# Feed-forward planes handled in pairs, two residual buffers, small products side by side, a new order: a one-core vision block on Trainium2

### Which function is being tuned?

```python
def act_quant(x):
    scale = 127.0 / jnp.clip(jnp.max(jnp.abs(x), axis=-1, keepdims=True), 1e-05)
    return jnp.clip(jnp.round(x * scale), -128, 127) / scale
...
h = bit_linear(x, w1)                    # 256 -> 1024, x and w quantised
h = depthwise_conv1d(h.transpose(0, 2, 1), conv_w, conv_b)   # 3 taps over the tokens
h = jax.nn.silu(h.transpose(0, 2, 1))
return bit_linear(h, w2)                 # 1024 -> 256, h quantised by its largest size per token
...
h = _layernorm(h + _L0_attn_ref(h, ...), axis=-1)
h = _layernorm(h + _L0_ffn_ref(h, ...), axis=-1)
```

### What was edited?

- `silu`, `ab`, `big`, `ys` and `yr` handle two planes in one instruction; the planes are centred, convolved and activated in place in `y` (the two-plane ring `cv` is gone). The largest sizes are kept for two planes in `tops`, and one more maximum, `bf`, joins them.
- The residual `h1` has two buffers, used in turn; the result is formed in them (`res` is gone).
- `xb` gives four products of 256 columns on 32 rows each, instead of two of 512, for each half of the contraction; `mg` reads them with weights laid out between zeros. The two decay products (`w2`) use 64 rows each and go to two banks. `fs` makes two products of 512 columns instead of four of 256.
- Nine products of 512 columns on zeros run on TensorE before the first real one.
- The order is a new list, and the banks are a written list in place of the rule.

```diff
+NWARM = 9
+ZEROED = 4
...
 ORDER = """
...
-silu2.0 n0.1 ab2.0 tu4.0 silu3.0 big2.0 tu5.0 ab3.0 ov1.1 tu6.0 c4.0 big3.0 z0.2 pw1.1 c5.0 conv4.0 eg0.1 n1.1 silu4.0 tu7.0 conv5.0 c6.0 t0.1 t1.1
...
+conv1.0 u7.0 ea.1 tu3.0 eu7.0 at.1 c3.0 conv2.0 tu4.0 eat.1 z0.2 sb.1 conv3.0 sa.1 silu1.0 tu5.0 emg1.1 tu6.0 o0.1 pmg1.1 c4.0 c5.0 conv4.0 pmg0.1
...
-            own = (5, 6, 7) if job[0] in "usfq" or job == "mx" or job[:2] == "tu" else (0, 1, 2, 3, 4)
-            b = min((b for b in own if free[b] < n), key=lambda b: free[b])
+            b = int(next(digits))
...
-        h1 = sb("h1", [P, NT, D])
+        h1s = [sb(f"h1_{n}", [P, NT, D]) for n in range(2)]
...
-        cv = sb("cv", [P, 2, CH])
-        ymax = sb("ymax", [P, CH])
+        tops = sb("tops", [P, 2, CH])
...
+            pe.wait_ge(zeroed, 1)
+            for _ in range(NWARM):
+                nc.tensor.matmul(ps("z0", 0)[:, :], zerob[:, :], zerob[:, :].unsqueeze(1).to_broadcast([P, NT, P]), start=True, stop=True)
...
             def xb(it):
 
+                c = TILES[it] * P // 2
                 pe.wait_ge(*last_made("x", it))
                 begin("xb", it)
                 for j in range(2):
-                    for rows in (slice(0, 32), slice(32, 64)):
-                        last = nc.tensor.matmul(ps("xb", it)[rows, 0:TILES[it] * P], w("wx1", j)[:, P:160], xmix[:, j, 0:TILES[it] * P], start=(j == 0), stop=(j == 1))
+                    for q in range(4):
+                        part = q % 2
+                        last = nc.tensor.matmul(ps("xb", it)[32 * q:32 * q + 32, 0:c], w("wx1", j)[:, P:160], xmix[:, j, part * c:(part + 1) * c],
+                                                start=(j == 0), stop=(j == 1))
...
+            def mug(j, it):
+
+                c, rows = TILES[it] * P // 2, slice(64 * j, 64 * j + 64)
+                pe.wait_ge(*made("exb", it))
+                begin(f"mg{j}", it)
+                for part in range(2):
+                    last = nc.tensor.matmul(ps(f"mg{j}", it)[:, part * c:(part + 1) * c], wx2b_sb[rows, part, j * P:(j + 1) * P], xpb[rows, 0:c], start=True, stop=True)
...
             def w2(it):
...
-                    last = nc.tensor.matmul(ps("w2", it)[:, part * c:(part + 1) * c], (w("ww2"), ww2b)[part][:, :], wh[:, 0:c], start=True, stop=True)
+                    begin(f"wd{part}", it)
+                for part in range(2):
+                    rows = slice(64 * part, 64 * part + 64)
+                    last = nc.tensor.matmul(ps(f"wd{part}", it)[:, 0:c], (w("ww2"), ww2b)[part][rows, :], wh[rows, 0:c], start=True, stop=True)
...
-                for n in range(TILES[it]):
-                    last = nc.tensor.matmul(ps(f"f{n // 2}", it)[:, (n % 2) * D:(n % 2 + 1) * D], lessw[:, :], colsum[:, :], start=(n % 2 == 0), stop=False)
+                for half in range(halves(it)):
+                    last = nc.tensor.matmul(ps(f"f{half}", it)[:, :], lessw[:, :], colsum[:, :].unsqueeze(1).to_broadcast([P, 2, D]), start=True, stop=False)
...
-            def silu(m, it):
...
-                nc.scalar.activation(y[:, m, 0:c], cv[:, m % 2, 0:c], ACT.Silu).then_inc(made(f"silu{m}", it)[0], 1)
...
+            def silu(two, it):
+
+                planes = y[:, 2 * two:2 * two + 2, 0:TILES[it] * P]
+                for m in (2 * two, 2 * two + 1):
+                    act.wait_ge(*made(f"conv{m}", it))
+                nc.scalar.activation(planes, planes, ACT.Silu).then_inc(made(f"silu{two}", it)[0], 1)
...
+            def yr(two, it):
+                act.wait_ge(*made(f"ys{two}", it))
+                planes = y[:, 2 * two:2 * two + 2, 0:TILES[it] * P]
+                nc.scalar.activation(planes, planes, ACT.Copy, bias=TO_WHOLE).then_inc(made(f"yr{two}", it)[0], 1)
...
+                nc.vector.tensor_tensor(tops[:, :, 0:c], tops[:, :, 0:c], sizes[:, :, 0:c], ALU.max).then_inc(made(f"big{two}", it)[0], 1)
+
+            def largest_of_two(it):
+                c = TILES[it] * P
+                dve.wait_ge(*made("big3", it))
+                nc.vector.tensor_tensor(tops[:, 0, 0:c], tops[:, 0, 0:c], tops[:, 1, 0:c], ALU.max).then_inc(made("bf", it)[0], 1)
...
-            def ys(m, it):
+            def ys(two, it):
...
+                nc.vector.tensor_tensor(planes, planes, S2[:, 0:c].unsqueeze(1).to_broadcast([P, 2, c]), ALU.mult).then_inc(made(f"ys{two}", it)[0], 1)
...
             def ef(half, it):
-                if it:
-                    dve.wait_ge(out_done, out_of(it - 1))
...
-                    last = nc.vector.scalar_tensor_tensor(out=res[:, n, :], in0=ps(job, it)[:, q * D:(q + 1) * D], scalar=inv2[:, n:n + 1],
+                    last = nc.vector.scalar_tensor_tensor(out=h1[:, n, :], in0=ps(job, it)[:, q * D:(q + 1) * D], scalar=inv2[:, n:n + 1],
```

More of the change, by code:

```diff
@@ new lines @@
+emk1.0 pmw1.0 emk0.0 emw0.0 pmk0.0 z1.1 ws.0 pmw0.0 pmk1.0 mrv1.0 ez1.1 ez0.1 mrv0.0 k.0 emr1.0 emr0.0 pmr1.0 emv1.0 w1.0 emv0.0 pmr0.0 mgg.0 ew1.0
+pmv0.0 ek.0 w2.0 emg0.0 r.0 pmv1.0 ew2.0 emg1.0 pmg0.0 h1.1 er.0 pmg1.0 ed.0 za0.2 eh1.1 sp.0 kda.0 g0.0 kdb.0 v1.0 a0.0 ev1.0 kdc.0 wp.0 eg0.0 a1.0
+g1.0 kdd.0 a2.0 wq.0 v0.0 a3.0 ev0.0 h0.1 ea.0 at.0 za1.2 eat.0 eh0.1 sb.0 sa.0 cp.0 d0.1 o0.0 x0.1 d1.1 o1.0 x1.1 eo0.0 eg1.0 ov0.0 pw0.0 xa.1 eo1.0
+cs.0 ov1.0 n0.0 pw1.0 xb.1 exa.1 mwk0.1 exb.1 n1.0 emw0.1 mrv0.1 emk0.1 pmw0.1 t0.0 t1.0 pmk0.1 z1.2 et1.0 et0.0 yg1.0 emr0.1 yg0.0 mwk1.1 ez1.2
@@ new lines @@
+pmr1.3 ef1.1 qt0.2 eqt1.2 w2.3 eqt0.2 ef0.1 k.3 pmr0.3 ew2.3 emv0.3 bs1.1 pmv1.3 r.3 ek.3 bs0.1 pmv0.3 u0.2 er.3 rr0.1 u1.2 ed.3 u2.2 sp.3 eu0.2 u3.2
+eu1.2 u4.2 nd0.1 kda.3 u5.2 fin0.1 v1.3 eu2.2 eu3.2 u6.2 eu4.2 kdb.3 tu0.2 ev1.3 v0.3 eu5.2 eu6.2 c0.2 kdc.3 u7.2 tu1.2 tu2.2 c1.2 a0.3 c2.2 kdd.3
+a1.3 ev0.3 a2.3 eu7.2 conv0.2 a3.3 tu3.2 ea.3 conv1.2 tu4.2 c3.2 at.3 c4.2 conv2.2 tu5.2 eat.3 tu6.2 sb.3 sa.3 emg1.3 silu0.2 o1.3 conv3.2 pmg1.3
+pmg0.3 conv4.2 o0.3 eo1.3 c5.2 rr1.1 ov1.3 ab0.2 conv5.2 tu7.2 pw1.3 g0.3 eo0.3 c6.2 ov0.3 silu1.2 n1.3 pw0.3 g1.3 conv6.2 ab1.2 c7.2 big1.2 silu2.2
@@ new lines @@
+eg0.3 n0.3 ab2.2 conv7.2 t0.3 t1.3 eg1.3 yh.3 big2.2 et1.3 et0.3 yg1.3 silu3.2 yg0.3 ab3.2 nd1.1 y0.3 fin1.1 big3.2 y1.3 bf.2 l0.3 mx.2 l1.3 lr0.3
+nb0.3 emx.2 lr1.3 ln0.3 sc2.2 nb1.3 am0.3 s2.2 fs.2 es2.2 ln1.3 ys0.2 ys1.2 yr0.2 ys2.2 fa0.2 yr1.2 fa1.2 ys3.2 fa2.2 yr2.2 fa3.2 am1.3 fa4.2 yr3.2
+fa5.2 xq0.3 fa6.2 xq1.3 qt0.3 fa7.2 eqt0.3 qt1.3 ef0.2 eqt1.3 u0.3 ef1.2 u1.3 eu0.3 u2.3 bs1.2 eu1.3 u3.3 eu2.3 u4.3 bs0.2 eu3.3 rr1.2 eu4.3 tu0.3
+rr0.2 u5.3 c0.3 tu1.3 eu5.3 conv0.3 u6.3 tu2.3 c1.3 tu3.3 c2.3 conv1.3 u7.3 eu6.3 eu7.3 conv2.3 c3.3 tu4.3 tu5.3 c4.3 conv3.3 tu6.3 silu0.3 tu7.3
@@ L82 @@
+conv4.3 c5.3 silu1.3 conv5.3 c6.3 ab1.3 conv6.3 ab0.3 c7.3 big1.3 silu2.3 conv7.3 ab2.3 big2.3 silu3.3 nd0.2 ab3.3 big3.3 bf.3 mx.3 emx.3 sc2.3 nd1.2
+s2.3 fs.3 es2.3 ys0.3 ys1.3 yr0.3 ys2.3 fa0.3 yr1.3 fa1.3 ys3.3 fa2.3 yr2.3 fa3.3 fa4.3 yr3.3 fa5.3 fin1.2 fa6.3 fa7.3 fin0.2 ef0.3 bs0.3 ef1.3 rr0.3
+nd0.3 bs1.3 fin0.3 rr1.3 nd1.3 fin1.3
 """.split()
@@ L131 @@
 EMPTIES |= {f"u{m}": f"eu{m}" for m in range(NM)} | {f"tu{m}": f"conv{m}" for m in range(NM)}
-BEGINS = {"a0": ["a"], "yh": ["y0", "y1"], "fs": ["f0", "f1"], "za0": ["z0"], "za1": ["z1"]}
+BEGINS = {"a0": ["a"], "w2": ["wd0", "wd1"], "yh": ["y0", "y1"], "fs": ["f0", "f1"], "za0": ["z0"], "za1": ["z1"]}
+BANKS = """
+01234501340101432504135204135214131452142154224135245214536217463475637567324572361405243027650762402342342304670342304576347620537234657042
+1034567210567213502415340534765347265034726305420713524167356476345763456743756437
+"""
 def banks():
-    place = {stage: n for n, stage in enumerate(LISTED)}
-    free = {b: -1 for b in range(8)}
+    digits = iter("".join(BANKS.split()))
     held, bank, before = {}, {}, {}
-    for n, (name, it) in enumerate(LISTED):
+    for name, it in LISTED:
         for job in BEGINS.get(name, [name] if name in EMPTIES and name not in ("y0", "y1", "z0", "z1") else []):
@@ L334, in _ @@
                 sp.dma_start(attw_sb[:, a:b], attw[:, a:b]).then_inc(w_att, 16)
-            for j in range(2):
-                sp.dma_start(wx2b_sb[32 * j:32 * j + 32, :], wx2b).then_inc(w_att, 16)
+            sp.wait_ge(zeroed, ZEROED)
+            for q in range(4):
+                sp.dma_start(wx2b_sb[32 * q:32 * q + 32, q % 2, :], wx2b).then_inc(w_att, 16)
             load(1, 1)
@@ L347, in _ @@
                     store(int(name[-1]), it)
-            sp.wait_ge(out_done, out_of(NPC - 1))
+            for it in (NPC - 2, NPC - 1):
+                sp.wait_ge(out_done[it % 2], out_of(it))
         @block.tensor
         def _(pe):
+            pe.wait_ge(zeroed, 1)
+            for _ in range(NWARM):
+                nc.tensor.matmul(ps("z0", 0)[:, :], zerob[:, :], zerob[:, :].unsqueeze(1).to_broadcast([P, NT, P]), start=True, stop=True)
             def begin(job, it):
@@ L397, in xb @@
                 for j in range(2):
-                    for rows in (slice(0, 32), slice(32, 64)):
```

(92 more changed lines are left out.)

92 lines of the change are left out of this document (34 added, 58 removed).

### What did one profiled run look like?

One profiled execution on the slowest core, in us unless ns is written; L12 is line 12 of the kernel. 1 busy time (PEld: TensorE's weight loads), 2 busy tenths in 40 slices (PEclk: granted clock), 3 DMA queues, 4 the chain that ended last, 5 costly groups with the idle time before them and its releaser, 6 DMA issues.

```text
span 307.9 us, 4123 instructions
## 1 busy us (share of the span) xinstructions
PE 261.3 (85%) x1262; PEld 149.2 (48%) x1262; DVE 237.1 (77%) x472; ACT 194.6 (63%) x331; POOL 78.4 (25%) x72
## 2 busy tenths in 40 slices
PE   3989999999999999998999999999999565744470
PEld 1433346475653754663455656644547444323250
DVE  0015799979697399899997898999989996479564
ACT  1022063532386998573988996548799866899562
POOL 1000870037713022008701320187007110100001
PEclk9999999999999999999999999999999998775565
DMA  7588003200000001500010000000000010000101
GB/s 216 176 297 365 0 2 102 89 16 0 1 2 0 2 0 14 192 2 0 1 68 2 0 3 0 2 0 2 0 2 1 0 71 0 0 0 0 69 2 68
DMA packets 5093, 13.61 MB, mean 44 GB/s; under 512 B 720, under 2 KB 2000, under 8 KB 4688
## 3 DMA queue, kind: packets, MB, share of 16 engines
q1 hardware_dynamic: 3776, 12.06, 11.2%
q10 hardware_dynamic: 1296, 1.29, 1.3%
HBM read 11.25 MB, written 2.10 MB: 43 GB/s over the span
## 4 chain that ended last, share of the span: by engine, by line
PE 48%; DVE 21%; issue 16%; ACT 7%; POOL 5%; DMA 1%; ACTq 0%; POOLq 0%; DVEq 0%
PE bank L363 14%; PE bank L376 10%; PE bank L523 4%; PE bank L552 4%; PE bank L583 3%; POOL mix L1099 3%; DVE mix L874 2%; PE bank L451 2%; PE bank L491 2%; DVE cv L1021 2%; POOL ostd L1109 2%; PE bank L399 2%; ACT cv L770 2%; PE bank L561 1%; DMA tokw_sb<-in_tokw 1%
## 5 line engine op out<-in xcount | busy, mean ns | idle before, releaser
L1099 POOL TENSOR_TENSOR mix<-mix,h 128x512 f32<-128x512 f32 x40 | 51.2, 1302 | 78.1 <-DVE mix L874 78.1
L376 PE MATMUL bank<-xT,tokw_sb 128*128 128x512 f32 x96 | 46.0, 628 | 5.1 <-DMA tokw_sb<-in_tokw 5.1
L1116 POOL TENSOR_TENSOR rs<-mv,cst 128x2 f32<-128x2 f32 x16 | 12.6, 787 | 103.6 <-DVE mv L975 103.1
L1021 DVE SCALAR_TENSOR_TENSOR cv<-bank,col,cv 128x480 f32<-128x480 f32 x32 | 22.8, 713 | 13.2 <-ACT cv L770 13.2
L874 DVE SCALAR_TENSOR_TENSOR mix<-bank,col,delta 128x512 f32<-128x512 f32 x40 | 28.2, 743 | 5.2 <-PE bank L363 5.2
L376 PEld LDWEIGHTS bank<-xT,tokw_sb 128*128 128x128 f32 x96 | 18.6, 201 | 27.5 <-issue 20.5
L363 PE MATMUL bank<-mix,attw_sb 128*128 128x512 f32 x64 | 30.1, 601 | 0.2 <-POOL mix L1099 0.2
L770 ACT ACTIVATE cv<-bank,col 128x512 f32<-128x512 f32 x32 | 24.5, 775 | 2.3 <-PE bank L561 1.2
L1109 POOL TENSOR_TENSOR ostd<-ovar,cst 128x8 f32<-128x8 f32 x8 | 13.9, 1736 | 43.5 <-DVE ovar L952 43.3
L561 PE MATMUL bank<-cst,ut 128*128 128x128 f32 x128 | 20.0, 296 | 4.6 <-ACT ut L625 2.5
L1024 DVE SCALAR_TENSOR_TENSOR cv<-bank,col,cv 128x480 f32<-128x480 f32 x32 | 23.0, 718 | 1.1
(11 more groups left out here) (123 smaller groups left out, 475.3 us busy)
## 6 DMA issues: line engine op xcount, KB each, us to landing
xT<-in_x SPq DMA_DIRECT2D x6, 768.0 KB, 4.3
y<-in_ffw SPq DMA_DIRECT2D x2, 1024.0 KB, 9.2
out_dram<-res SPq DMA_DIRECT2D x8, 256.0 KB, 2.1
xT<-in_x SPq DMA_DIRECT2D x6, 256.0 KB, 6.1
attw_sb<-in_attw SPq DMA_DIRECT2D x1, 1088.0 KB, 6.5
tokw_sb<-in_tokw ACTq DMA_DIRECT2D x6, 128.0 KB, 6.3
tokw_sb<-in_tokw ACTq DMA_DIRECT2D x1, 256.0 KB, 7.3
cst<-in_consts ACTq DMA_DIRECT2D x1, 210.0 KB, 7.0
```

What stands on the lines that cost most here:

```text
L376: last = nc.tensor.matmul(ps(f"z{j}", it)[:, 0:c], tokw_sb[:, t, j * P:(j + 1) * P], xT[:, t, 0:c], start=(t == 0), stop=(t == KT - 1))
L1021: nc.vector.scalar_tensor_tensor(out=c3[:, :, 1:L], in0=u3[:, :, 0:L - 1], scalar=col[:, c:c + 1], in1=c3[:, :, 1:L], op0=ALU.mult, op1=AL ...
L1099: nc.gpsimd.tensor_tensor(mix[:, n, 0:c], mix[:, n, 0:c], h0s[it % 2][:, j, 0:c], ALU.add).then_inc(made(f"pm{name}{j}", it)[0], 1)
```

### What were the times without the change?

| | |
|---|---|
| time, median of 3 runs | 312.19 us (311.67 to 312.2) |
| profiled execution: time, span | 310.0 us, 307.9 us |
| TensorE matmul busy | 261.3 us, 85% |
| VectorE busy | 237.1 us, 77% |
| ScalarE busy | 194.6 us, 63% |
| GpSimd busy | 78.4 us, 25% |
| mean granted TensorE clock | 0.939 |

### What happened to the run time?

| | before | after |
|---|---|---|
| time, median | 312.09 us (311.67 to 312.2) | 302.78 us (301.56 to 303.39) |
| profiled span | 307.9 us | 300.4 us |
| TensorE, VectorE, ScalarE busy | 261.3, 237.1, 194.6 us | 258.8, 233.4, 183.9 us |

The account below looks back on a forecast made before the run. TensorE was taken to set the pace from about 30 to 245 us, ScalarE with VectorE behind it the last 60 us. 312.2 - 5 - 2 - 1 = 304.2, plus 0.5 for waits, gave 304.7 us, between 298 and 311.

Parts of the forecast that it names:

- Small products: TensorE's xb products from 1.84 to about 0.9 us, decay products 0.4 less: 1.3 us a group, about 5 us in all.
- The step that TensorE is 98% busy there: TensorE sets the pace from about 30 to 245 us, so nearly all of the 5 us counts on the path.
- The start: First 24 passes on TensorE lose 3.1 us to cold array or arriving data; half put down to warm-up, 2 us gained.
- ScalarE's saving: 1024 columns in about 880 ns: 0.37 us a pair, 4.5 us a group, mostly off the path before 245 us.
- VectorE's 0.15 us a pair: VectorE's doubled operation takes 1222 ns against 688 for a single one, saving 0.15 us a pair.
- The tail: Last group, where ScalarE sets the pace: 3.0 us from silu and size, against 2.5 us of added chain; about 1 us faster.
- the longer chain: At the end: silu and size 0.25 each, maximum 0.5, one more 0.7, first scaling and rounding 0.75; 2.5 us slower.
- Residual buffers: Free residual buffers and planes let ScalarE run ahead, worth little where TensorE is full; no gain entered in the sum.
- The new order: New order and bank list may open waits, 0.5 us added; at worst some 2 us at each group boundary.
- The first two terms of the forecast: 5 us from TensorE's narrower products and 2 us from its warm-up at the start.

### Why was the prediction right in time and wrong in what carries it?

The time was forecast at 304.7 us and came out at 302.78, inside 298 to 311. The main cause of the 9.3 us is the new order with its bank list, taken together with what it makes room for. With everything else of the change in place but the old order and bank rule, the kernel took 325.8 us (ratio 1.0436), slower than before; with the small products and the nine early products alone in the old order it took 311.4 us (0.9993), no gain beyond an uncertainty of 1.5 us. The list and the bank numbers were not tried apart, and the old order was tried with one placing of the pairs only. In the new order the parts do pay: taking one out cost 8.3 us for the early norm of the last group, 5.9 us for the pairs, 4.9 us for the small products and 2 us for the nine products (0.7%, uncertain). These sum to 21 us, more than the 9.3 us of the whole, since each was taken from a list made for it and the clock moved with them; they are not shares.

Point by point:

- Small products, forecast 5 us on the path. The size was right: the xb products went from 1.84 to 1.00 us, and putting all of the small products back to their wide form in the changed kernel cost 4.9 us, with 2.8 us of uncertainty. The reason was half right. The step that TensorE is 98% busy there, and so nearly all of it on the path, failed as a rule: in the old order the same savings, with 2.3 us at the start, turned into waits (TensorE idle 9.4 us from 30 to 230 us, for 5.8) and a lower clock, and the time stayed at 311.4 us. In that list a TensorE that was 98% busy stood closely behind the other engines; the new list, which moves its next work forward, let most of the same savings through. Nor was TensorE full up to 245 us: before the change it was busy 1.48 of the 5 us from 240 on and then waited for VectorE.
- The start, forecast 2 us as half of a gap of 3.1, which is 1.55. Without the nine products the same 30 passes took 15.60 us, with them 13.95: 1.65 us. In the old order it was 2.3 us (24 passes, 11.10 us for 13.41). The forecast lies between them.
- ScalarE's saving, forecast 0.37 us a pair. This term was mis-sized: 1061 ns for two times 624 is 0.19 us. The forecast took its slope between 256 and 512 columns from two different instructions (499 and 624 ns), of which the shorter reads its scale per partition. By the slope of silu alone, (1061 - 624) / 512 = 0.85 ns a column, 256 columns would cost about 405 ns, so that other instruction is some 94 ns dearer. ScalarE lost 10.7 us of work in all (194.6 to 183.9), not the 18 of twelve pairs in four groups. VectorE's 0.15 us a pair was right (1219 ns for 1370). The Trainium skill, in "VectorE: DVE Perf Modes", section on the errata of SBUF sources, gives ScalarE a fixed 224 cycles for each instruction at 1.2 GHz, 187 ns; the measured 0.19 us a pair agrees.
- The tail, forecast 1 us faster in all. From the last attention product to the end it got 3.0 us shorter (63.1 to 60.1 us), by 2.5 us ahead of the up-projection, 1.2 us in the convolution, less 0.7 us behind it. The pairs' own part, 1.2 less 0.7, is 0.5 us; the 2.5 us come with the earlier norm, which the forecast had not priced. Of the longer chain, foreseen at 2.5 us, only the first scaling and rounding stand behind the convolution: foreseen at 0.75, they took 0.95 us more (4.21 us for 3.26 from the product of the scales to the down-projection). The rest of the chain lies inside the convolution's stretch and was not measured by itself.
- Residual buffers, forecast as "worth little where TensorE is full". This step failed by what it left out: they are worth something where TensorE is not full, in the last group, and the forecast put nothing there. Before, its norm waited for the residual sum of the group before (2.27 us of ScalarE, 4.35 us of TensorE idle); making it wait again in the changed kernel cost 8.3 us measured, of which 5.2 us stand in the trace between the two points that the edit touches. The buffers need the list: with both of them in the old order TensorE waited 6.7 us in all for the quantised input, for 6.1 in the kernel before and 0.5 in the kernel after.
- The new order, put down as 0.5 us of new waits. This step failed most: 23 us lie between the change and the same contents in the old order as tried.
- What the forecast left out: the clock, and VectorE behind TensorE. After a wait of 1.46 us for VectorE the granted clock of the kernel after fell to 0.50 from 228 us on and 40 passes took 3.1 us longer than at the full clock. Most of that was hidden: in the kernel without the nine products these passes ran at the full clock behind the same wait, TensorE then waited 1.99 us for VectorE, and it was 1.2 us further on. The first two terms of the forecast add up to 7 us; 4.5 had arrived at the last attention product, and by that trace an estimated 5.7 would have with the clock kept. The rest most likely went in waits for VectorE, 98% busy there; no run tests that by itself.

That the sum came out near is in part luck. Of the 7.5 us of span in the traces 4.5 lie ahead of the last attention product, where 7 were forecast, and 3.0 behind it, where 1 was, and 2.5 of these come from the norm that the forecast put at nothing; the misses stand on both sides.

The Trainium skill, "Perfetto Trace Analysis", section Optimizing Scalar/DVE Operations, says that grouping into larger operations helps a saturated engine, and that breaking them up may let work finish sooner where Scalar and Vector are not saturated but cause bubbles on others. The runs agree with the first: pairs gained 5.9 us in the new order, where VectorE is 98% busy. The second fits the old order, where pairs came with 7.9 us of VectorE waits for sizes and single planes had 0.8; the pairs were not broken up there.

### What carries over to other kernels?

In this kernel, whose engines each run a fixed list, a saving was worth what the list let through. In another of the kind, try each part both in the old list and taken out of the new one before giving it a price. Look for the one wait at a group's edge that an extra buffer removes, and move the work forward in the list as well; with both buffers and the old list TensorE still waited 3.81 us at the last such edge, for 4.35 before. A fixed cost is to be read from two lengths of the same instruction, with the same operands.

### What did the runs show of the hardware?

The clock fell in one run and not in another, behind the same waits. Behind one and the same 2.95 us wait, the same 16 passes took 3.69 us in the kernel before, clock 1.00, and 5.38 us in the old order with the small products and the nine early ones added, clock 0.67 and then 0.50. The Trainium skill, "TensorE: Matmul & The Clock Gate", Part 1, gives two states of the clock, 1.2 GHz for an idle array and 2.4 GHz for a busy one; the stretches at 0.50 and 1.00 agree. The 0.60 of the kernel after from 228 to 230 us is a mean: in stretches of 0.4 us it shows 0.98 and then 0.50.

The same program showed it too. The kernel after and the kernel whose last norm was put behind the sum of the group before are the same up to that norm, and at 175 us they stood 0.2 us apart. From 205 to 210 us, behind a wait of 1.44 us for ScalarE in both, the clock was 1.00 in the one and 0.70 in the other, and the same 32 passes of an attention product then began at 226.16 and 228.40 us.

The granted clock does not show everything at the start. It reads 1.00 while the nine bf16 products of 512 columns took 4.02 / 9 = 0.447 us each; ten passes of the same length took 2.33 us at 257 us, 0.23 each. The Trainium skill, "TensorE: Matmul & The Clock Gate", Part 1, also gives 426.7 ns from start to start for products of 512 columns on a cold array, which agrees with the time within 5% and not with the profile's 1.00.

The kernel before spread from 309.5 to 314.3 us in the later runs, where the first four lay within 311.7 to 312.2, which is why differences of one per cent between experiments are not called certain here. The time went with the mean granted clock: 309.5 to 310.1 us in its runs at 0.939, 313.1 to 314.3 at 0.924, with one run that does not fit, 310.8 us at 0.954.
